# The next rows of x are normalised and turned ahead by VectorE and DMA instead of by TensorE, with some moves at the ends and three small buffers placed last in SBUF

## The chip, the cores and the metric

One core of a Trainium2 chip runs the kernel. A core has five engines with a queue of instructions each: TensorE (PE, matmuls; its weight loads are listed as PEld), VectorE (DVE), ScalarE (ACT), GpSimd (POOL) and SyncE (SP), which here only issues DMAs. The metric is the device time of one execution in microseconds (us), lower is better. A profiled execution gives the trace; its span is the time from its first to its last instruction.

## What is computed

The input `x` has 8 batches of 512 tokens with 512 values, in fp32. The reference, cut to what matters:

```python
xn   = layernorm(x)                                  # over the 512 values
q, k, v = xn @ W_Q[h] + b_Q, xn @ W_K[h] + b_K, xn @ W_V[h] + b_V     # 16 heads of 128
probs = softmax(causal(q @ k.T / sqrt(128)))
s    = sum over h of (probs @ v) @ W_O[h] + b_O
g    = silu(fp8_quant_dequant(xn) @ fp8_quant_dequant(ffn_w).T + ffn_b)
out  = x + s * g
```

The two scales of the quantisation are maxima over the whole normalised input and the whole weight, so statistics of all 8 batches are needed before the first FFN matmul.

## The kernel before

**Numbers.** Every fp32 matmul of the attention is split: an operand a is kept as `a_hi` (rounded to fp32r) and `a_lo` (the rest), and `product` (L357 to L359) issues three matmuls, hi x hi, hi x lo and lo x hi, into one PSUM bank. So each operand is made twice: ScalarE copies the result from PSUM to `_hi` (the `split_` functions), VectorE subtracts to make `_lo` (the `rest_` functions). Weights are split likewise (ScalarE hi, GpSimd lo). The FFN is bf16.

**Loops.** The 8 batches form 4 groups of 2 (`GROUPS`, `GB`). A group's normalised tokens stand transposed in `xT_hi` and `xT_lo`. The 16 heads form 8 pairs per group (`HP`), 32 pairs `n` in all. A pair has four units `k` (batch `b = k // 2` of the group, head `h = k % 2` of the pair), 128 units `u = 4n + k`. In unit u TensorE does the scores of u (`scores_ps`); in units that have one, the FFN matmul of a token tile (`k_ps`, bf16); q of unit u + 1 (`q_ps`); in odd units two output tiles (`o_ps`, `project_out`); k of unit u + 1 (`k_ps`); probabilities times v of unit u - 1 (`weigh_v`, `z_ps`); v (`project_v`, in `q_ps`); in even units the two output tiles here. VectorE takes the row minimum of the negated scores (L1118), makes `q_lo`, `k_lo`, `z_lo` and `v_lo`, adds output tiles to `acc` (L1059), and turns the probabilities by 32x32 blocks (`turn`, L1097) into `turned`. SP stores these to DRAM (`turned_rows`) and loads them back with the blocks regrouped, so that `pT_hi` (ACT, L641) and `pT_lo` (DVE, L1077) are the transposed probabilities that `z_ps` needs one unit later.

**Order.** Every engine's order is written out by hand in `pair` of that engine; semaphores connect them. Pairs 0 to 3 are "early": beside the attention they compute the statistics of the six chunks of x that follow the first group (`beside`, `chunk_stats`, `chunk_peaks`), and quantise the FFN weight in pair 3. Pairs 4 to 6 do two FFN tiles each, later pairs one.

**The change of group.** Pairs 7, 15 and 23 (`next_group`) bring in the next two batches. VectorE normalises the 4 tiles of a batch (L891) at the end of unit 0 and in unit 2 (`normalise_batch`). In units 1 and 3 TensorE transposes them by `front` (L367, 8 transposes of 128x128 ahead of v and 8 behind), through the two banks of `o_ps`. ScalarE makes `xT_hi` (`split_x`), VectorE `xT_lo` (`rest_x`). SP loads the next group's x into `xn` once the transposes of the pair are done. GpSimd finishes the old group's output tiles (`finish`: times the gate, plus x, store) in the pairs around it, with x fetched into the two rows of `xres`.

**Memory.** `least`, `rowsum` and `rowinv` (16 bytes a partition each, placed at steps of 32) stand behind `probs` and in front of `turned`, `pT_hi`, `pT_lo`, `pT_last`, `v_last`, `q_first`, `k_first`, `z_hi`, `z_lo`, `acc`, `gate`, `xres` and the FFN's buffers. So these begin 224 bytes past a multiple of 512, while `xT`, `xn`, the weights, `qk_hi`, `qk_lo`, `v_hi`, `v_lo` and `probs` begin at 128 past one. The lists of `sb(...)` calls set this order.

Of the kernel before, what the change touches and what calls it, by code (L numbers as in the profile page):

```python
# [71 lines left out]
def attention_gated_ffn(nc, x, W_Q, W_K, W_V, W_O, b_Q, b_K, b_V, b_O, ffn_w, ffn_b, out):  # L72
# [6 lines left out]
    ffn_rows = ffn_w.rearrange("(t p) d -> p t d", p=P)  # L79
    turned_rows = nc.dram_tensor("turned_rows", [P, QB * PT_BLOCKS * B], F32).ap()  # L80

    with ExitStack() as ctx:
# [23 lines left out]
        least = sb("least", [TT])  # L106
        rowsum = sb("rowsum", [TT])
        rowinv = sb("rowinv", [TT])
# [24 lines left out]
        peak, peaks = sb("peak", [2]), sb("peaks", [2])  # L133
        scale_xw, inv_xw, half_scale = sb("scale_xw", [2]), sb("inv_xw", [2]), sb("half_scale", [1])
# [14 lines left out]
        last_o_ps = [*o_ps, q_ps, k_ps]  # L149
        z_blocks = z_ps[:].rearrange("p (i a c) -> p a i c", a=QB, c=B)  # L150
# [4 lines left out]
        first_loaded = [sem(f"first_loaded{t}") for t in range(TT)]  # L155
        stats_loaded = [sem(f"stats_loaded{slot}") for slot in range(2)]
# [33 lines left out]
        def over_pairs(eng, pair):  # L190


            for n in range(FFN_PAIR + 1):
                pair(n, early=True)
            with eng.Fori(FFN_PAIR + 1, HP - 1) as n:
                pair(n, twice=True)
            for group in range(GROUPS - 1):
                start = (group + 1) * HP
                pair(start - 1, next_group=group + 1)
                pair(start)  # L200
                pair(start + 1)
                with eng.Fori(start + 2, start + HP - 1) as n:
                    pair(n)
            pair(PAIRS - 1, last=True)
# [22 lines left out]

        def ffn_tile(n, k, early, twice, last):
# [5 lines left out]
            return n if k == (1 if last else 3) else None  # L234

        def quantise_steps(n, k, place, early, twice, last):
# [10 lines left out]
            steps = {(0, "after z"): range(0, 4), (1, "before k"): range(4, 6)}  # L247
# [4 lines left out]
        def _(sp):  # L252
# [34 lines left out]
            def pair(n, early=False, next_group=None, last=False):  # L287
                coming = [held(sp, head(n + 1, h)) for h in range(2)]
                for k in range(4):
                    if not (last and k == 3):  # L290
                        turn(n, k)
                    if early and n == 1 and k == 3:
# [19 lines left out]
                    if early and k % 2 == 1 and STAT_CHUNKS * n + 2 + k // 2 < CHUNKS:  # L312
                        load_chunk(STAT_CHUNKS * n + 2 + k // 2)
                    if next_group is not None and k == 3:
                        sp.wait_ge(x_turned, next_group * GT + GT)
                        for b in range(GB):
                            load_x(b, (next_group * GT + GT if next_group < GROUPS - 1 else TILES - GT) + b * TT)
# [19 lines left out]
            with sp.Fori(FFN_PAIR + 1, HP - 1) as n:  # L337
                pair(n)
            for group in range(GROUPS - 1):
                start = (group + 1) * HP  # L340
                pair(start - 1, next_group=group + 1)
                with sp.Fori(start, start + HP - (1 if group < GROUPS - 2 else 2)) as n:
                    pair(n)
            pair(PAIRS - 2)
# [9 lines left out]
        def _(pe):  # L354
# [6 lines left out]
            def front(b, t, count):  # L361

                pe.wait_ge(xn_ready, count)
                if t >= 2:
                    pe.wait_ge(xT_lo_done, count - 2)
                for kt in range(KT):
                    last = nc.tensor.transpose(o_ps[t % 2][:, kt * P:(kt + 1) * P],  # L367
# [54 lines left out]
            def project_out(b, t, count):  # L422
                if not (isinstance(count, int) and count <= 2):
                    pe.wait_ge(acc_done, count - 2)
                for h in range(2):
# [3 lines left out]
                last.then_inc(o_made, 1)  # L429
# [45 lines left out]
            def pair(n, early=False, twice=False, next_group=None, last=False):  # L475
                first = early and n == 0
                for k in range(4):
# [12 lines left out]
                    if more:  # L490
                        nb, nh = ((k + 1) % 4) // 2, (k + 1) % 2
                        if k == 3:
                            pe.wait_ge(wqk_lo_done, n * 2 + 3)
                        if k == 0:
# [5 lines left out]
                    def out_tiles():  # L500

                        if k == 2:
                            pe.wait_ge(wo_lo_done, n + 1)
                            if next_group is not None:
                                pe.wait_ge(xT_lo_done, next_group * GT + TT)
                        count = n * 8 + (k - 2) * 2
                        z_unit = u - 1 if h == 0 else u - 2
# [17 lines left out]
                    if next_group is not None and h == 1:  # L525
                        base = next_group * GT + b * TT
                        pe.wait_ge(acc_done, n * 8 + 2 * k - 2)
                        for t in range(2):
                            front(b, t, base + t + 1)
                    if not (last and k >= 2):  # L530
# [5 lines left out]
                        if k == 2 and next_group is not None:  # L536
                            pe.wait_ge(xT_lo_done, next_group * GT + TT)
                        pe.wait_ge(qk_lo_done, u * 2 + 3)
                        project_v(1 if k < 2 else 0, h)
# [30 lines left out]
        def _(act):  # L570
# [12 lines left out]
            def split_x(b, t, count):  # L583
                act.wait_ge(x_turned, count)
                tokens = slice(b * SEQ + t * P, b * SEQ + (t + 1) * P)
                nc.scalar.activation(xT_hi[:, :, tokens], o_ps[t % 2][:].rearrange("p (k c) -> p k c", k=KT),
                                     ACT.Copy).then_inc(xT_hi_done, 1)

# [61 lines left out]
            def pair(n, early=False, twice=False, next_group=None, last=False):  # L650
                first = early and n == 0
                for k in range(4):
# [24 lines left out]
                    if chunk is not None:  # L677
# [7 lines left out]
                    front = next_group is not None and h == 1  # L685
# [3 lines left out]
                    if front:  # L689
                        act.wait_ge(quant_step, n * 6 + b)  # L690
                        for t in range(2):
                            split_x(b, t, next_group * GT + b * TT + t + 1)
                    if early and n == FFN_PAIR - 1 and k == 3:
                        square_roots(3, slice(GT, TILES))
                    late = twice
# [7 lines left out]
                    if not (last and k >= 2):  # L703
                        split_v(1 if k < 2 else 0, h, n * 4 + 3 + k)
# [3 lines left out]
                    if front:  # L708
                        for t in range(2, TT):
                            split_x(b, t, next_group * GT + b * TT + t + 1)  # L710
# [17 lines left out]
        def _(pool):  # L728
# [42 lines left out]
            def finish(group, tiles):  # L771

                for tile in tiles:
                    nth = held(pool, group * GT + tile)
                    slot = tile % 2
                    if tile >= 2:

                        wait_apart(pool, out_stored[slot], group * (GT * 8) + (tile // 2) * 16)
                    pool.dma_start(xres[:, slot, :], x_rows[:, ds(nth, 1), :].rearrange("p t d -> p (t d)")).then_inc(xres_loaded, 16)
# [4 lines left out]
                    pool.wait_ge(xres_loaded, nth * 16 + 16)  # L784
                    nc.gpsimd.tensor_tensor(xres[:, slot, :], xres[:, slot, :], acc[:, tile, :], ALU.add).then_inc(final_step, 1)
                    wait_apart(pool, final_step, nth + 1)
                    pool.dma_start(out_rows[:, ds(nth, 1), :].rearrange("p t d -> p (t d)"), xres[:, slot, :]).then_inc(out_stored[slot], 16)

            def pair(n, last=False, group=None, done_group=None):


                if isinstance(n, int) and n == FFN_PAIR:
                    pool.wait_ge(peak_ready, 1)
                    nc.gpsimd.partition_all_reduce(peaks[:], peak[:], P, RMAX).then_inc(peaks_ready, 1)
                    pool.wait_ge(ffn_quant, 1)
# [442 lines left out]
```

## Time and profile before

| | us |
|---|---|
| median of 3 runs | 1971.15 |
| lowest, highest | 1968.56, 1974.52 |
| the profiled execution: its time | 1968.62 |
| its span | 1966.8 |

The rows of the trace come below. In a row of a timeline stand the start and the length in us, engine, line, operation, output<-inputs and shapes; in square brackets the idle time of the engine before it and what released it. Matmuls overlap, so the pace of a run of matmuls is read from starts, not from lengths. Two lines of one name, as `q_ps` for q and for v, differ in shape.

### The profile page before, as it was taken

How to read it: one execution, taken by the hardware profiler on the slowest of the kernel's cores; microseconds unless marked ns; L12 is line 12 of the kernel's file. 1: busy time of each engine (PE TensorE's matmuls, PEld its weight loads, DVE VectorE, ACT ScalarE, POOL GpSimd, SP SyncE). 2: the span in 40 equal slices, each digit the busy share in tenths (PEclk: the TensorE clock that was granted, in tenths of full speed). 3: DMA queues.
4: the chain of work that ended last, by engine and by line, in shares of the span. 5: the costliest groups of instructions: out<-in, count | busy, mean ns of one | idle time of the engine just before them, and what ended most of it. 6: DMA issues, size and time to landing. Idle time of an engine off the chain costs nothing.

```text
span 1966.8 us, 34603 instructions
## 1 busy us (share of the span) xinstructions
PE 1947.5 (99%) x10824; PEld 1694.3 (86%) x10824; DVE 1441.6 (73%) x3390; ACT 1283.4 (65%) x2975; POOL 422.4 (21%) x247
## 2 busy tenths in 40 slices
PE   8999999999999999999999999999999999999997
PEld 7888888888888888888888888888888888888886
DVE  6888877777766766766877667676687776677676
ACT  5777756666666666666666666666666666666564
POOL 1111101211531211122251121111235112211113
PEclk9999999999999999999999999999999999999999
DMA  5654364433754344444465543444446444443433
GB/s 188 188 150 147 114 177 126 123 108 110 231 157 123 116 118 120 126 135 123 119 209 153 137 124 101 120 131 123 134 125 208 138 124 137 122 115 114 136 103 97
DMA packets 215247, 267.86 MB, mean 136 GB/s; under 512 B 14529, under 2 KB 177905, under 8 KB 215153
## 3 DMA queue, kind: packets, MB, share of 16 engines
q1 hardware_dynamic: 210992, 253.05, 45.1%
q0 software_dynamic: 4160, 13.63, 2.1%
q8 instruction: 50, 0.82, 0.2%
q14 instruction: 45, 0.36, 0.1%
HBM read 175.01 MB, written 91.62 MB: 136 GB/s over the span
## 4 chain that ended last, share of the span: by engine, by line
PE 96%; DVE 2%; ACT 1%; DMA 1%; issue 0%; SPq 0%; DVEq 0%; POOL 0%; ACTq 0%
PE q_ps L357 12%; PE q_ps L359 12%; PE q_ps L358 12%; PE o_ps L359 6%; PE o_ps L357 6%; PE o_ps L358 6%; PE k_ps L357 6%; PE k_ps L358 6%; PE k_ps L359 6%; PE z_ps L357 4%; PE z_ps L359 4%; PE z_ps L358 3%; PE scores_ps L357 3%; PE scores_ps L359 3%; PE scores_ps L358 3%; PE k_ps L434 1%
## 5 line engine op out<-in xcount | busy, mean ns | idle before, releaser
L659 ACT ACTIVATE probs<-probs,least 128x128 f32<-128x128 f32 (+3 forms) x512 | 282.7, 553 | 236.3 <-DVE least L1118 233.9
L357 PE MATMUL q_ps<-wv_hi,xT_hi 128*128 128x256 f32 x1016 | 297.6, 293 | 0.0
L359 PE MATMUL q_ps<-wv_hi,xT_lo 128*128 128x256 f32 x1016 | 287.5, 283 | 0.0
L358 PE MATMUL q_ps<-wv_lo,xT_hi 128*128 128x256 f32 x1016 | 287.3, 283 | 0.0
L740 POOL TENSOR_TENSOR wo_lo<-raw_qk,wo_hi 128x1024 fp32r<-128x1024 f32 x32 | 76.8, 2400 | 933.6 <-ACT wo_hi L581 907.3
L740 POOL TENSOR_TENSOR wqk_lo<-raw_qk,wqk_hi 128x1024 fp32r<-128x1024 f32 x64 | 161.9, 2530 | 498.9 <-ACT wqk_hi L573 489.8
L1077 DVE TENSOR_TENSOR pT_lo<-turned,pT_hi 128x512 fp32r<-128x512 f32 x254 | 190.1, 781 | 79.7 <-ACT pT_hi L641 79.6
L675 ACT ACTIVATE probs<-probs,rowinv 128x128 f32<-128x128 f32 (+3 forms) x512 | 245.0, 555 | 0.5 <-DVE rowinv L1128 0.5
L1097 DVE STREAM_TRANSPOSE turned<-probs 128x128 f32<-128x128 f32 x762 | 235.5, 369 | 0.0
L1118 DVE CUSTOM_DVE_ANT_0 probs<-scores_ps,mask 128x128 f32<-128x128 f32 (+3 forms) x512 | 224.0, 486 | 6.7 <-issue 0.2
L357 PE MATMUL q_ps<-xT_hi,wqk_hi 128*128 128x512 f32 x512 | 206.6, 404 | 0.4 <-DVE v_lo L908 0.2
L357 PE MATMUL o_ps<-wo_hi,z_hi 128*128 128x512 f32 x508 | 201.8, 397 | 1.7 <-issue 1.7
L359 PE MATMUL o_ps<-wo_hi,z_lo 128*128 128x512 f32 x508 | 201.4, 397 | 0.0
L908 DVE TENSOR_TENSOR v_lo<-q_ps,v_hi 128x512 fp32r<-128x512 f32 x127 | 87.6, 690 | 154.9 <-ACT v_hi L599 154.8
L358 PE MATMUL o_ps<-wo_lo,z_hi 128*128 128x512 f32 x508 | 200.5, 395 | 0.0
L359 PE MATMUL q_ps<-xT_hi,wqk_lo 128*128 128x512 f32 x512 | 200.2, 391 | 0.0
L358 PE MATMUL q_ps<-xT_lo,wqk_hi 128*128 128x512 f32 x512 | 200.2, 391 | 0.0
L357 PE MATMUL k_ps<-xT_hi,wqk_hi 128*128 128x512 f32 x512 | 199.5, 390 | 0.0
L358 PE MATMUL k_ps<-xT_lo,wqk_hi 128*128 128x512 f32 x512 | 199.4, 389 | 0.0
L359 PE MATMUL k_ps<-xT_hi,wqk_lo 128*128 128x512 f32 x512 | 199.2, 389 | 0.0
L358 PEld LDWEIGHTS q_ps<-wv_lo,xT_hi 128*128 128x128 f32 x1016 | 195.1, 192 | 0.1
L357 PEld LDWEIGHTS q_ps<-wv_hi,xT_hi 128*128 128x128 f32 x1016 | 195.1, 192 | 0.1
(154 smaller groups left out, 4493.0 us busy)
## 6 DMA issues: line engine op xcount, KB each, us to landing
turned_rows<-turned SPq DMA_DIRECT2D x127, 640.0 KB, 2.9
turned<-turned_rows SPq DMA_DIRECT2D x508, 160.0 KB, 3.3
raw_qk<-in_L_attn_W_Q_dram SPq DMA_DIRECT2D x64, 256.0 KB, 3.9
raw_qk<-in_L_attn_W_K_dram SPq DMA_DIRECT2D x64, 256.0 KB, 4.4
raw_v<-in_L_attn_W_V_dram SPq DMA_DIRECT2D x32, 512.0 KB, 5.2
raw_qk<-in_L_attn_W_O_dram SPq DMA_DIRECT2D x32, 512.0 KB, 5.0
xn<-in_L_attn_x_dram SPq DMA_DIRECT2D x9, 1024.0 KB, 9.2
gate<-in_L_attn_x_dram SPq DMA_DIRECT2D x6, 1024.0 KB, 8.2
```

Source lines behind the costliest of these rows:

```text
L357: nc.tensor.matmul(ps, left_hi, right_hi, start=first, stop=False, skip_group_check=True)
L358: nc.tensor.matmul(ps, left_hi, right_lo, start=False, stop=False, skip_group_check=True)
L359: return nc.tensor.matmul(ps, left_lo, right_hi, start=False, stop=last, skip_group_check=True)
L434: last = nc.tensor.matmul(k_ps[:], xq[:, kt, :], ffn_wT[:, kt, :], start=kt == 0, stop=kt == KT - 1)
L659: e = nc.scalar.activation(probs[:, cols], probs[:, cols], ACT.Exp, bias=least[:, i:i + 1], scale=-1.0, accum_out=rowsum[:, i:i + 1])
L675: nc.scalar.activation(probs[:, cols], probs[:, cols], ACT.Copy, scale=rowinv[:, i:i + 1]).then_inc(scaled, 1)
L740: nc.gpsimd.tensor_tensor(lo, raw, hi.bitcast(F32), ALU.subtract).then_inc(done, 1)
L908: nc.vector.tensor_tensor(v_lo[:, b, tiles, :], ps[:].rearrange("p (t e) -> p t e", t=2), v_hi[:, b, tiles, :].bitcast(F32), ALU.subtract) ...
L1077: nc.vector.tensor_tensor(pT_lo[:, :, c0 * B:c1 * B], turned[:, :, c0:c1, :].rearrange("p a x c -> p a (x c)"), pT_hi[:, :, c0 * B:c1 * B] ...
L1097: ins = nc.vector.transpose(block, keys)
L1118: nc.vector.tensor_tensor_reduce(probs[:, cols], scores_ps[:, S_AT[i]:S_AT[i] + (i + 1) * P], mask[:, (TT - 1 - i) * P:], -SCALE, BIG, ALU ...
```

## The change

1. Staging. In 12 units (groups 1 to 3, four halves of two tiles each) VectorE normalises two tiles of the next group's x and turns them by 32x32 blocks into `xres` (`stage_x`); SP stores that to DRAM (`x_staged_rows`) and loads it back into `xn` regrouped (`turn_x`), as for the probabilities. For group 1 these are units 3, 3, 1 and 3 of pairs 4, 5, 6 and 6, for groups 2 and 3 unit 3 of the pairs with n % 8 = 3 to 6. In the pair that changes the group ScalarE and VectorE make `xT_hi` and `xT_lo` from `xn` (`split_staged_x`, `rest_staged_x`, the last two tiles of a group in unit 0 of the next pair); `front` and `normalise_batch` are gone from it. x of the next group is loaded in unit 3 of a group's first two pairs. In that pair two steps of the FFN's quantisation move from unit 1 to 2, and `split_wqk(0)` behind `split_v`.
2. GpSimd's `finish` goes by two tiles, with a function that fetches the two rows of x ahead (`fetch_rows`), and its order against the weight splits changes.
3. Pair 0: the first four transposes go to four PSUM banks (`o_ps0`, `o_ps1`, `q_ps`, `k_ps`); in unit 0 the probabilities are scaled (ACT) and turned (DVE) ahead of `q_hi` and `q_lo`, and v of the second batch goes to `z_ps`; centring and maximum of chunk 0 move from unit 1 to unit 2, and a load of a chunk from unit 1 to 2.
4. Pairs 2 and 3: the maximum over tokens moves from unit 3 of pair 2 to unit 0 of pair 3, and the scales that wait for GpSimd's maximum over partitions from "after max" to "before v" in it.
5. Unit 2 of the last pair: TensorE does the first head of both output tiles before it waits for the last `z_lo`.
6. The three 16-byte buffers stand behind the large ones; those that followed them begin at 128 past a multiple of 512, as the others do.

The pairs that were loops on the engines are written out, except in the last group. The diff, cut to its core:

```diff
+    x_staged_rows = nc.dram_tensor("x_staged_rows", [P, 2 * D], F32).ap()
...
         probs = sb("probs", [P_COLS])
-        least = sb("least", [TT])
-        rowsum = sb("rowsum", [TT])
-        rowinv = sb("rowinv", [TT])
...
+        least, rowsum, rowinv = (sb(c, [TT]) for c in ("least", "rowsum", "rowinv"))
...
+        front_ps = [last_o_ps, [*o_ps, *o_ps]]
...
+        def stage_of(n):
+            m = n % HP
+            if n < HP:
+                halves = {4: {3: 0}, 5: {3: 1}, 6: {1: 2, 3: 3}}
+            else:
+                halves = {3: {3: 0}, 4: {3: 1}, 5: {3: 2}, 6: {3: 3}}
+            return (n // HP + 1, halves[m]) if m in halves else None
...
+            def turn_x(group, b, half):
+                count = (group - 1) * 4 + b * 2 + half
+                sp.wait_ge(x_staged, count + 1)
+                sp.wait_ge(x_back, 16 * QB * count)
+                sp.dma_start(x_staged_rows, xres[:].rearrange("p s d -> p (s d)")).then_inc(x_stored, 16)
+                sp.wait_ge(x_stored, 16 * count + 16)
+                for q in range(QB):
+                    rows = x_staged_rows.rearrange("(a k) (b c) -> k a b c", a=QB, b=QB)[:, :, q, :]
+                    tiles = xn[q * B:(q + 1) * B, b * TT + 2 * half:b * TT + 2 * half + 2, :]
+                    sp.dma_start(tiles.rearrange("p s d -> p (s d)"), rows).then_inc(x_back, 16)
...
                         turn(n, k)
+                    if stage is not None and k in stage[1]:
+                        turn_x(stage[0], stage[1][k] // 2, stage[1][k] % 2)
...
-                    if next_group is not None and h == 1:
-                        base = next_group * GT + b * TT
-                        pe.wait_ge(acc_done, n * 8 + 2 * k - 2)
-                        for t in range(2):
-                            front(b, t, base + t + 1)
...
-                    if next_group is not None and h == 1:
-                        for t in range(2, TT):
-                            front(b, t, base + t + 1)
...
+                        if last and k == 2:
+                            for i in range(2):
+                                project_out(0, i, count + 1 + i, heads=(0,))
+                            pe.wait_ge(z_lo_done, u)
+                            for i in range(2):
+                                project_out(0, i, count + 1 + i, heads=(1,))
+                            return
...
+            def split_staged_x(group, b, tiles):
+                if b == 0:
+                    act.wait_ge(qk_made, group * (HP * 8) - 4)
+                act.wait_ge(quant_step, (group * HP - 1) * 6 + b)
+                act.wait_ge(x_back, (group - 1) * (16 * QB * 4) + (b + 1) * (16 * QB * 2))
+                for t in tiles:
+                    tokens = xT_hi[:, :, b * SEQ + t * P:b * SEQ + (t + 1) * P].rearrange("p k (a c) -> p a k c", a=QB)
+                    nc.scalar.activation(tokens, staged_x(b, t), ACT.Copy).then_inc(xT_hi_done, 1)
...
+                    if next_group is not None and k == 1:
+                        split_staged_x(next_group, 0, (2, 3, 0, 1))
                     if more:
                         split_qk(1, u + 1, next_head)
...
+                    if next_group is not None and k == 3:
+                        split_staged_x(next_group, 1, (2, 3, 0, 1))
...
+            def stage_x(group, b, half):
...
+                for t in range(at, at + 2):
+                    normalise(t, group * GT + t)
+                for i in range(2):
+                    dve.wait_ge(xn_ready, group * GT + at + i + 1)
+                    ins = nc.vector.transpose(x_staging[:, :, i, :, :].rearrange("p q k c -> p k q c"),
+                                              xn[:, at + i, :].rearrange("p (k q c) -> p k q c", q=QB, c=B))
+                ins.then_inc(x_staged, 1)
...
+                if (n, k, place) == (0, 2, "before v"):
+                    chunk_peaks(0, 0)
+                if (n, k, place) == (0, 2, "after v"):
+                    chunk_peaks(0, 1)
...
-                if (n, k, place) == (FFN_PAIR - 1, 3, "before v"):
-                    token_peak()
                 if n == FFN_PAIR:
                     if (k, place) == (0, "after max"):
+                        token_peak()
+                    if (k, place) == (0, "before v"):
                         scales()
-                    if (k, place) == (0, "before v"):
                         quantise_weight(0)
...
+                    if more and not begin:
                         rest_qk(0, u + 1, next_head)
...
                         turn(u)
+                    if begin:
+                        rest_qk(0, u + 1, next_head)
...
+                    stage_part("before k")
+                    if next_group is not None and k == 1:
+                        rest_staged_x(next_group, 0, (2, 3))
```

What the change does to the order of instructions, at three places. TensorE, unit 1 of pair 7 (the first that changes the group), from the end of `z_ps` on; before:

```order
L418 MATMUL z_ps<-pT_last,v_last 128x128
L367 MATMUL o_ps<-ident,xn 128x128 x8
L357 MATMUL q_ps<-wv_hi,xT_hi 128x256
...
L359 MATMUL q_ps<-wv_hi,xT_lo 128x256
L367 MATMUL o_ps<-ident,xn 128x128 x8
L389 MATMUL scores_ps<-k_first,q_first 128x128
```

The two rows of L367 are gone in the changed kernel; the matmuls of v follow `z_ps` at once, and the scores of the next unit follow v. The same holds in unit 3.

VectorE, unit 3 of pair 4, a unit with a staged half, from the turn of the probabilities to `v_lo`; changed:

```order
L1214 STREAM_TRANSPOSE turned<-probs 128x2x4x32 x2
L1142 SCALAR_TENSOR_TENSOR gate<-quant_m,quant_v 128x512
L1176 TENSOR_TENSOR acc<-o_ps,acc 128x512 x2
L977 TENSOR_SCALAR xn<-xn,mv,rstd 128x512 x2
L992 STREAM_TRANSPOSE xres<-xn 128x4x4x32 x2
L1013 SCALAR_TENSOR_TENSOR k_lo<-k_ps,bias,k_hi 128x512
L1200 SCALAR_TENSOR_TENSOR z_lo<-z_ps,bias,z_hi 128x512
L1019 TENSOR_TENSOR v_lo<-q_ps,v_hi 128x512
```

The rows of L977 and L992, four instructions, are new in this unit and stand between the accumulation and `k_lo`; the other rows stood there before in this order.

VectorE, unit 0 of pair 0, from the reciprocal of the row sums on; before, then changed:

```order
L1128 RECIPROCAL rowinv<-rowsum 128x4
L902 SCALAR_TENSOR_TENSOR q_lo<-q_ps,bias,q_hi 128x512
L1097 STREAM_TRANSPOSE turned<-probs 128x4x32
L1097 STREAM_TRANSPOSE turned<-probs 128x2x4x32 x2
...
L902 SCALAR_TENSOR_TENSOR k_lo<-k_ps,bias,k_hi 128x512
```

```order
L1253 RECIPROCAL rowinv<-rowsum 128x4
L1214 STREAM_TRANSPOSE turned<-probs 128x4x32
L1214 STREAM_TRANSPOSE turned<-probs 128x2x4x32 x2
...
L1013 SCALAR_TENSOR_TENSOR q_lo<-q_ps,bias,q_hi 128x512
L1013 SCALAR_TENSOR_TENSOR k_lo<-k_ps,bias,k_hi 128x512
```

The turn of the first probabilities has moved ahead of `q_lo`, which now stands directly before `k_lo`.

## Rows read from the trace of the kernel before

**Rows 1.** The page, busy time of each engine, share of span, instructions.

```profile
PE 1947.5 (99%) x10824; PEld 1694.3 (86%) x10824; DVE 1441.6 (73%) x3390; ACT 1283.4 (65%) x2975; POOL 422.4 (21%) x247
```

**Rows 2.** Windows: length; busy PE, PEld, DVE, ACT, POOL; granted clock, DMA share, GB/s.

```profile
580.00:920.00 340.00, 340.00 (x1889) 296.33 (x1888) 237.03 (x569) 220.26 (x516) 56.72 (x23) 1.00 0.44 123
```

**Rows 3.** The chain of waits in order of time: start, length, what.

```profile
433.14 0.88 PE k_ps L434 x4
...
557.78 0.88 PE k_ps L434 x4
...
617.76 0.88 PE k_ps L434 x4
...
917.62 0.88 PE k_ps L434 x4
...
958.18 0.87 PE o_ps L367 x8
...
1041.33 0.88 PE k_ps L434 x4
...
1401.16 0.88 PE k_ps L434 x4
...
1524.85 0.88 PE k_ps L434 x4
...
1942.26 1.22 DVE acc L1059 x2
```

**Rows 4.** The timeline of VectorE in unit 3 of a steady pair.

```profile
688.21 0.75 DVE L902 SCALAR_TENSOR_TENSOR k_lo<-k_ps,bias,k_hi 128x512 fp32r<-128x512 f32 x1 [1.13 <-ACT k_hi L593]
...
692.25 0.69 DVE L908 TENSOR_TENSOR v_lo<-q_ps,v_hi 128x512 fp32r<-128x512 f32 x1 [1.94 <-ACT v_hi L599]
```

**Rows 5.** Groups of instructions on VectorE: count, busy us, mean ns, idle before.

```profile
L1097 DVE STREAM_TRANSPOSE turned<-probs 128x256 f32<-128x256 f32 x508 | 189.0, 410 | 0.0
...
L1097 DVE STREAM_TRANSPOSE turned<-probs 128x128 f32<-128x128 f32 x254 | 72.4, 285 | 0.0
...
L891 DVE TENSOR_SCALAR xn<-xn,mv,rstd 128x512 f32<-128x512 f32 x32 | 21.5, 735 | 0.1
```

**Rows 6.** The page, DMA issues: count, KB each, us to landing.

```profile
turned_rows<-turned SPq DMA_DIRECT2D x127, 640.0 KB, 2.9
```

**Rows 7.** The timeline of TensorE, waits in pairs 0, 3 and 31.

```profile
47.21 0.50 PE L357 MATMUL z_ps<-pT_hi,v_hi 128*128 128x512 f32 x1 [1.40 <-DVE pT_lo L1077]
...
53.44 0.46 PE L389 MATMUL scores_ps<-k_first,q_first 128*128 128x128 f32 x2 [1.29 <-DVE k_lo L902]
...
210.19 0.50 PE L357 MATMUL z_ps<-pT_hi,v_hi 128*128 128x512 f32 x1 [0.66 <-DVE pT_lo L1077]
...
1939.79 0.47 PE L357 MATMUL o_ps<-wo_hi,z_hi 128*128 128x512 f32 x1 [1.70 <-issue]
```

**Rows 8.** The timeline of VectorE in unit 0 of pair 3.

```profile
207.47 0.16 DVE L960 TENSOR_TENSOR peaks<-peaks 128x1 f32<-128x1 f32 x1 [2.14 <-POOL peaks L794]
```

**Rows 9.** The timeline of TensorE over a steady unit 3.

```profile
681.19 0.39 PE L357 MATMUL o_ps<-wo_hi,z_hi 128*128 128x512 f32 x1
...
684.00 0.40 PE L357 MATMUL k_ps<-xT_hi,wqk_hi 128*128 128x512 f32 x1
...
684.69 0.39 PE L357 MATMUL k_ps<-xT_hi,wqk_hi 128*128 128x512 f32 x1
...
686.73 0.40 PE L357 MATMUL z_ps<-pT_hi,v_hi 128*128 128x512 f32 x1
...
688.47 0.36 PE L357 MATMUL q_ps<-wv_hi,xT_hi 128*128 128x256 f32 x1
...
691.42 0.39 PE L389 MATMUL scores_ps<-k_first,q_first 128*128 128x128 f32 x2
...
692.54 0.40 PE L357 MATMUL scores_ps<-k_hi,q_hi 128*128 128x512 f32 x1
...
693.23 0.39 PE L357 MATMUL q_ps<-xT_hi,wqk_hi 128*128 128x512 f32 x1
```

More of the change, by code:

```diff
@@ L194, in over_pairs @@
                 pair(n, early=True)
-            with eng.Fori(FFN_PAIR + 1, HP - 1) as n:
-                pair(n, twice=True)
+            for n in range(FFN_PAIR + 1, HP - 1):
+                pair(n, twice=True, stage=stage_of(n))
             for group in range(GROUPS - 1):
@@ L201, in over_pairs @@
                 pair(start + 1)
-                with eng.Fori(start + 2, start + HP - 1) as n:
-                    pair(n)
+                if group == GROUPS - 2:
+                    with eng.Fori(start + 2, start + HP - 1) as n:
+                        pair(n)
+                else:
+                    pair(start + 2)
+                    for n in range(start + 3, start + HP - 1):
+                        pair(n, stage=stage_of(n))
             pair(PAIRS - 1, last=True)
@@ L336, in _ @@
                 pair(n, early=True)
-            with sp.Fori(FFN_PAIR + 1, HP - 1) as n:
-                pair(n)
+            for n in range(FFN_PAIR + 1, HP - 1):
+                pair(n, stage=stage_of(n))
             for group in range(GROUPS - 1):
@@ L341, in _ @@
                 pair(start - 1, next_group=group + 1)
-                with sp.Fori(start, start + HP - (1 if group < GROUPS - 2 else 2)) as n:
-                    pair(n)
-            pair(PAIRS - 2)
+                for b in range(GB):
+                    pair(start + b)
+                if group == GROUPS - 2:
+                    with sp.Fori(start + GB, start + HP - 2) as n:
+                        pair(n)
+                    pair(start + HP - 2)
+                else:
+                    pair(start + GB)
+                    for n in range(start + 3, start + HP - 1):
+                        pair(n, stage=stage_of(n))
             pair(PAIRS - 1, last=True)
@@ L473, in turn_ffn_weight, with pair @@
                     last.then_inc(ffn_turned, 1)
-            def pair(n, early=False, twice=False, next_group=None, last=False):
+            def pair(n, early=False, twice=False, next_group=None, last=False, stage=None):
                 first = early and n == 0
@@ L703, in pair @@
                     if not (last and k >= 2):
[L704 removed]
+                        split_v(1 if k < 2 else 0, h, n * 4 + 3 + k, z_ps if begin else q_ps)
                     if k == 2 and not last and late:
@@ L1098, in turn, with pair @@
                 ins.then_inc(turned_done, 1)
-            def pair(n, early=False, twice=False, next_group=None, last=False):
+            def pair(n, early=False, twice=False, next_group=None, last=False, stage=None):
                 first = early and n == 0
@@ L1106, in pair, with stage_part @@
                     gated = ffn_tile(n, k, early, twice, last)
+                    def stage_part(place):
+                        half = staged_half(stage, k, place, twice)
+                        if half is not None:
+                            stage_x(*half)
                     def quantise_part(place):
@@ L1133, in pair @@
                         next_head = head(n + 1, 0) if k == 3 else head(n, (k + 1) % 2)
+                    if more and not begin:
                         rest_qk(0, u + 1, next_head)
@@ L1178, in pair @@
                     if not (last and k >= 2):
[L1179 to L1182 removed]
+                        rest_v(1 if k < 2 else 0, h, n * 4 + 3 + k, z_ps if begin else q_ps)
+                    if early:
+                        beside(n, k, "after v")
                     quantise_part("after v")
[L1184 to L1185 removed]
                     if last and k == 2:
```

177 lines of the change are left out of this document (106 added, 71 removed).

## The prediction

> **What bounds the kernel now.** I read the engine totals first: TensorE is busy for 99% of the span, VectorE for 73%, ScalarE for 65% [rows 1]. Then a window in the middle of a run of equal pairs, 580 to 920 us: there TensorE is busy for all of the 340.00 us, at its full granted clock (1.00 of 2.4 GHz) and with the DMA engines at 0.44 [rows 2]. So outside a few places nothing that other engines do ahead of time is worth anything, and only two kinds of change can shorten the run: fewer or shorter TensorE instructions, or the removal of the stalls that are left. The chain of waits finds them. Its line `PE k_ps L434 x4` is the FFN matmul of a pair, once a pair, and so a clock for pairs: from 557.78 to 617.76 a steady pair takes 59.98 us. The three pairs that change the group are measured with the pair behind each: 433.14 to 557.78 is 124.64 us, 917.62 to 1041.33 is 123.71, 1401.16 to 1524.85 is 123.69 [rows 3]. Two steady pairs are 119.96, so a change of group costs 4.68, 3.75 and 3.73 us, 12.2 in all. The profiled execution took 1968.62 us, 2.5 below the median of the runs (1971.15); I sum on the profiled one and add 2.5 at the end.
>
> **Change of group: TensorE.** The change removes 32 TensorE transposes of each of the three changes of group, in four packs of 8. One pack takes 0.87 us on the chain [rows 3], so 4 x 0.87 = 3.48 us per change and 10.4 in all. The other 12.2 - 10.4 = 1.8 us are waits around them. Removing the transposes is certain to save TensorE 10.4 us, since it is the busy engine; the waits may go or stay, for the transition still has four copies of ScalarE and four subtractions of VectorE in each of its odd units, as before, only reading SBUF instead of PSUM. I take half of them: 11.3, between 10.4 and 12.2.
>
> **The same work elsewhere: VectorE.** What TensorE no longer does, VectorE and DMA do earlier, in 12 units (four per group). Each such unit gets two normalisations and two 32x32-block transposes of 128x512. A normalisation takes 735 ns; it is not new work but moved out of the transition pair. A transpose of 128x512 does not occur before; 128 columns take 285 ns and 256 take 410, so 125 per further 128, and I estimate 660 for 512 [rows 5]. Bounds: 0.41 (no more than the 256-column one) to 0.82 (twice it). Together 2 x 0.735 + 2 x 0.66 = 2.8 us (2.3 to 3.1). They stand between the accumulation of the outputs and `k_lo`. In a steady unit with k = 3 VectorE idles 1.13 us before `k_lo` and 1.94 before `v_lo` [rows 4]. So the first 1.13 us are hidden, `k_lo` ends 1.7 us later, at 690.6 in place of 688.96, and the matmuls that read it, the scores of the next unit, start at 691.42 [rows 9]: 0.8 us to spare. `z_lo` behind it also moves, and by `v_lo` the unit has caught up, because 1.13 + 1.94 is more than 2.8. So these halves cost 0; without the cover at `v_lo` each would cost up to 1.7 us, 12 x 1.7 = 20 us.
>
> **SyncE and the DMA queues.** Each half issues one store of 512 KB and four loads of 128 KB on SP's queue behind the unit's own turn of the probabilities. The store of the probabilities, 640 KB, lands after 2.9 us [rows 6]; the new one carries 4/5 of its bytes. SP is held through the store only, some 3 us plus the issues. What is queued behind it is the loading of weights for two pairs later, and then the next unit's turn, which comes a unit (15 us) after this one. The DMA engines are at 0.44 [rows 2]. Cost 0; a late turn would show at the `z_ps` matmul, the one consumer. GpSimd's new order of the group's finish stands off every path here: 21% busy [rows 1].
>
> **Start, pair 3, end.** In pair 0 the `z_ps` matmuls wait 1.40 us for the first turned probabilities, and the scores 1.29 for `k_lo` [rows 7], 2.7 together. The change scales and turns the probabilities of unit 0 ahead of `q_lo`, and takes the chunk's statistics out of unit 1. The first wait loses the length of one such operation, the second goes, but the second turn is not earlier, and the statistics now lie in units 2 and 3, whose VectorE is about as full. I take half, 1.3, between 0 and 2.7. In pair 3 VectorE stands idle for 2.14 us for GpSimd's maximum [rows 8], and TensorE 0.66 at the `z_ps` behind it [rows 7]. The move fills that idle time; the quantisation of the FFN weight behind it then starts earlier. I take 0.5, between 0 and 2.1. At the end TensorE stands for 1.70 us before an `o_ps` [rows 7]. The change fills it with the heads that are ready, but the chain runs there through VectorE, whose accumulation at 1942.26 is in the chain again [rows 3], so I take 0.1, between 0 and 1.7. Without the placing: 11.3 + 1.3 + 0.5 + 0.1 = 13.2 us, between 10.4 and 18.7.
>
> **The placing.** Three buffers of 16 bytes go from the middle of SBUF to its end: everything allocated behind them, the probabilities turned for V, `z_hi`, `z_lo`, `q_first`, `k_first`, moves by 96 bytes, from 224 to 128 past a multiple of 512, where x, the weights, q, k, v and the probabilities already stand. Does TensorE feel an address? In the steady unit three stages have an operand that moves: `o_ps` (stationary `z`), 681.19 to 684.00, 12 matmuls in 2.81 us or 234.2 ns each; `z_ps` (moving probabilities), 1.74 us; the scores (one of ten), 1.81 us. The stage `k_ps` has no such operand: its last nine, 684.69 to 686.73, go at 226.7 ns each, same shape and same type [rows 9]. If `o_ps` ran at that pace, a unit would save 12 x 7.5 ns = 0.09 us, and 127 units 11.4 us. For it speaks that both stages stream 128x512 and reload the stationary operand every time. Against it: the last three scores, 692.54 to 693.23, read only operands that stand well already and go at 230 ns each, so a slower pace need not come from an address; and no row shows one operand at both places. So 0 from below; from above the three stages at 226.7 instead of 234.2, 3.2% of 2.81 + 1.74 + 1.81 = 6.36, or 0.20 a unit and 26 us. The nearest row is `k_ps`, and I take 11, for `o_ps` alone.
>
> The 234.2 and 226.7 ns occur while the same four engines work. The Trainium skill, "SBUF — State Buffer", section "Who interferes with whom", says that TensorE never waits for another engine's SBUF port; `k_ps` settling beside the same traffic agrees, so by that rule contention is not what lengthens `o_ps`, and if nothing else depends on place either, the sum is 13.2 and not 24.2.
>
> **Rivals.**
> A, the forecast: staging hidden and `o_ps` at the pace of `k_ps`: 11 + 13.2 = 24.2 us, 1968.62 - 24.2 = 1944.4, as a median 1947 (1942 to 1951 with half the bounds of the small terms).
> A+, the scores and `z_ps` settle too: 13.2 + 26 = 39 at most, median 1932; between that and A, about 1930 to 1941. Against it are the scores, as above. (The Trainium skill, "TensorE: Matmul & The Clock Gate", section "Back-to-back issue gap", gives 512/2.4 + 2.5 = 216 ns as the warm pace; the settled fp32r row is at 226.7, so the trace does not agree for this type, and by the page's figure as an estimate `o_ps` would give 28 us.)
> B, the placing does nothing: only 13.2, median 1958 (1952.5 to 1961 by the bounds). For it: 7 ns more in one stage may belong to its PSUM banks or its stationary slices and not to their address.
> C, the staging is not hidden. VectorE is the place: `k_lo` late in 12 units. Above 0.8 us of lateness more than I count, every us costs 12 us. With the placing at nothing, the run is slower than before by 0.3% (5.9 us; about what a measurement of this kernel can tell from no change) when 13.2 + 5.9 = 19.1 us are lost, 1.6 a half, so when a half takes 2.8 + 0.8 + 1.6 = 5.2 us: transposes of 1.9 us each instead of 0.66. Median 1977 and above. A half of 4.2 to 5.2 us brings it within 0.3% of no change. Against it: the price of a transpose by columns in two rows; for it: this one reads and writes in pieces of 32 columns, which no row of this length shows.
> D, the moves at the start turn into waits in units 2 and 3: takes up to 2 us from any of these; inside the ranges.
>
> **Chances.** A 0.45, A+ 0.10, B 0.33, C without change 0.06, C slower 0.06. Faster by over 0.3% (below 1965): A, A+ and B, 0.88; within 0.3%: 0.06; slower: 0.06. The likeliest is A at 1947. From 1937 to 1962 lie A, B and the upper part of A+, about 0.83.
>
> **What would show it.** In the new trace the FFN matmuls of the changes of group must lie within 0.5 us of two steady pairs, with no `o_ps` transpose between. A steady pair says which of A and B holds: 59.98 - 4 x 0.09 = 59.6 for A, 59.98 for B; and twelve `o_ps` in 2.72 us or in 2.81. In the staging units VectorE's `k_lo` must end before the scores start, and TensorE show no stall longer than 0.2 us there; if it names `k_lo` or the `z_ps` of the next unit waits for `pT_lo`, it is C, by VectorE or by SP. I am wrong if the steady pair grows, if stalls appear in units 2 and 3 beyond 2.7 us, or if the transpose takes over 1.2 us.

## The result and the profile after

The changed kernel takes 1943.46 us (median of 4 runs, 1942.44 to 1945.14) against 1970.74 before (4 runs, 1968.56 to 1974.52): ratio 0.9864, 95% interval 0.9848 to 0.9879. Forecast were 1947, between 1937 and 1962. On a second chip it took 1940.69 against 1969.57, ratio 0.9854 (0.9837 to 0.9870). The gain is 27 to 29 us; 24.2 were forecast.

The engine totals of the changed kernel's profiled execution (span 1943.3 us, time 1945.14) answer to [rows 1], the window 580 to 920 us to [rows 2]. Columns as there.

```profile
PE 1925.0 (99%) x10696; PEld 1684.9 (87%) x10728; DVE 1466.1 (75%) x3414; ACT 1283.6 (66%) x2975; POOL 421.9 (22%) x247
...
580.00:920.00 340.00, 339.59 (x1886) 297.39 (x1891) 249.75 (x583) 224.76 (x523) 58.98 (x24) 1.00 0.45 134
```

TensorE is still the bound, and its busy time is 22.5 us shorter; VectorE's is 24.5 us longer, which cost nothing: from the starts of the scores, the pairs with a staged half (11 to 14) take 59.57 to 59.58 us, as those without (8 to 10) do. The FFN matmuls, once a pair, are the clock for pairs as in [rows 3]. In this trace the record of one of the four is missing each time, so the rows count three; differences between starts hold. The timeline of TensorE in the changed kernel:

```profile
431.05 0.81 PE L490 MATMUL k_ps<-ffn_wT,xq 128*128 128x512 bf16 x3
...
550.21 0.81 PE L490 MATMUL k_ps<-ffn_wT,xq 128*128 128x512 bf16 x3
...
609.78 0.81 PE L490 MATMUL k_ps<-ffn_wT,xq 128*128 128x512 bf16 x3
...
1384.50 0.81 PE L490 MATMUL k_ps<-ffn_wT,xq 128*128 128x512 bf16 x3
...
1503.64 0.81 PE L490 MATMUL k_ps<-ffn_wT,xq 128*128 128x512 bf16 x3
```

A steady pair is 609.78 - 550.21 = 59.57 us, 0.41 less than before. The first change of group with the pair behind it is 119.16, the third 119.14: two steady pairs to 0.02 us, where it was 124.64 and 123.69. And a steady unit 3, which answers to [rows 9]:

```profile
1685.79 0.39 PE L412 MATMUL o_ps<-wo_hi,z_hi 128*128 128x512 f32 x1
...
1688.51 0.39 PE L412 MATMUL k_ps<-xT_hi,wqk_hi 128*128 128x512 f32 x1
...
1691.23 0.39 PE L412 MATMUL z_ps<-pT_hi,v_hi 128*128 128x512 f32 x1
```

The twelve matmuls of `o_ps` take 2.72 us, as many as the twelve of `k_ps`; before they took 2.81. In the even units, where they stand behind the narrower matmuls of v, they take 2.75 in place of 2.81.

A unit with a staged half, in the timeline of VectorE, answers to [rows 4], and the scores that read its `k_lo`, in that of TensorE, stand below it:

```profile
736.68 1.28 DVE L1176 TENSOR_TENSOR acc<-o_ps,acc 128x512 f32<-128x512 f32 x2
737.88 1.90 DVE L977 TENSOR_SCALAR xn<-xn,mv,rstd 128x512 f32<-128x512 f32 x2
739.70 1.29 DVE L992 STREAM_TRANSPOSE xres<-xn 128x512 f32<-128x512 f32 x2
740.92 0.71 DVE L1013 SCALAR_TENSOR_TENSOR k_lo<-k_ps,bias,k_hi 128x512 fp32r<-128x512 f32 x1
741.55 0.73 DVE L1200 SCALAR_TENSOR_TENSOR z_lo<-z_ps,bias,z_hi 128x512 fp32r<-128x512 f32 x1
743.29 0.69 DVE L1019 TENSOR_TENSOR v_lo<-q_ps,v_hi 128x512 fp32r<-128x512 f32 x1 [1.01 <-ACT v_hi L664]
```

```profile
742.46 0.39 PE L444 MATMUL scores_ps<-k_first,q_first 128*128 128x128 f32 x2
```

`k_lo` ends at 741.63, 0.83 us before the scores. The idle time before `k_lo` is used up, and half of that before `v_lo`: the half is hidden.

**The two ends.** One thing was not in the forecast. In this execution the clock falls at the start. The wait of TensorE for the bias rows and one in the last pair, from its timeline, and the windows around them (columns as in [rows 2]; the last but two is the granted clock):

```profile
14.38 0.34 PE L504 MATMUL z_ps<-ident,quant_v 48*128 48x48 f32 x1 [2.67 <-DMA quant_v<-in_L_attn_b_V_dram]
...
1924.36 0.50 PE L412 MATMUL z_ps<-pT_hi,v_hi 128*128 128x512 f32 x1 [2.28 <-DVE pT_lo L1194]
```

```profile
11.50:14.40 2.90, 0.23 (x3) 0.02 (x1) 2.13 (x5) 1.77 (x3) 1.95 (x1) 0.90 1.17 299
14.40:20.00 5.60, 5.60 (x16) 4.59 (x17) 3.06 (x9) 1.29 (x2) 4.72 (x2) 0.50 1.05 389
...
1922.30:1924.30 2.00, 0.00 (x0) 0.00 (x0) 1.46 (x4) 2.00 (x6) 0.30 (x1) 1.00 0.34 131
1924.30:1928.30 4.00, 3.94 (x17) 3.80 (x18) 1.38 (x4) 1.77 (x4) 3.50 (x4) 0.63 0.00 0
```

The first four tiles now leave TensorE through four banks without a wait between them, so all waiting that was spread lies in one piece of 2.67 us ahead of the bias rows, which come when their DMA comes. From 14.4 to 20 us TensorE then runs at 0.50 of its clock, the lower of its two levels (1.2 of 2.4 GHz): 16 matmuls in 5.6 us. The first scores start at 31.08 us, against 28.07 before. At the end the same: two waits of before, 1.70 us [rows 7] and one of 1.19 at the same `z_ps`, have become one of 2.28, and the clock is 0.63 in the four us behind it. The trace of before has 1.00 in both places, of which two windows:

```profile
16.00:18.00 2.00, 2.00 (x10) 1.65 (x9) 1.97 (x7) 0.10 (x1) 2.00 (x2) 1.00 1.05 389
...
1949.70:1951.70 2.00, 2.00 (x18) 1.86 (x16) 0.22 (x2) 0.87 (x2) 1.62 (x3) 1.00 0.00 0
```

### The profile page after: what moved, and what is told of

It reads as the page before. It is cut to its first block, busy times and chain, and to the rows that moved or that the text cites. A ratio compares the mean times of both kernels' runs of the same rounds, so it can differ in the third digit from the quotient of the medians.

```text
span 1943.3 us, 32013 instructions
## 1 busy us (share of the span) xinstructions
PE 1925.0 (99%) x10696; PEld 1684.9 (87%) x10728; DVE 1466.1 (75%) x3414; ACT 1283.6 (66%) x2975; POOL 421.9 (22%) x247
## 4 chain that ended last, share of the span: by engine, by line
PE 96%; DVE 1%; DMA 1%; ACT 1%; SPq 1%; issue 0%; DVEq 0%; ACTq 0%
PE q_ps L412 12%; PE q_ps L413 12%; PE q_ps L414 12%; PE k_ps L412 6%; PE k_ps L413 6%; PE o_ps L412 6%; PE k_ps L414 6%; PE o_ps L413 6%; PE o_ps L414 6%; PE z_ps L414 4%; PE z_ps L412 4%; PE z_ps L413 4%; PE scores_ps L412 3%; PE scores_ps L414 3%; PE scores_ps L413 3%; PE z_ps L473 1%
## 5 line engine op out<-in xcount | busy, mean ns | idle before, releaser
L1214 DVE STREAM_TRANSPOSE turned<-probs 128x128 f32<-128x128 f32 x762 | 241.2, 373 | 0.6 <-ACT probs L741 0.5
```

The costliest lines, as they stand in the source:

```text
L1214: ins = nc.vector.transpose(block, keys)
```

## The experiments

**The placing, by itself and undone.** The kernel before with the three small buffers moved (first), and the changed kernel with them back in their old place (second):

```diff
-        least = sb("least", [TT])
-        rowsum = sb("rowsum", [TT])
-        rowinv = sb("rowinv", [TT])
...
+        least, rowsum, rowinv = (sb(c, [TT]) for c in ("least", "rowsum", "rowinv"))
```

> The kernel before with the three 16-byte buffers moved to the end of SBUF and nothing else. Theory (TensorE feels where the operands of o_ps and z_ps begin): a steady pair goes from 59.98 to 59.57 us as in the changed kernel, 128 units x 0.1 = 12 to 13 us in all, so about 1958 against 1971; the changes of group still cost 3.7 us each and more. Rival (the steady pair became shorter because loops were written out or work was moved): the steady pair stays at 59.98 and the time at 1971.

> The changed kernel with the three small buffers back in front of the turned probabilities. Theory: the steady pair is 59.98 us again, the time 12 to 13 us above the changed kernel, about 1956; what is left against before, some 14 us, is the staging and the ends. Rival: the time stays at 1943 and the steady pair at 59.57.

Measured: the placing alone 1957.17 against 1969.57, ratio 0.9938 (0.9922 to 0.9955), 12.4 us. Without the placing 1954.62, ratio 0.9921 (0.9907 to 0.9935), 15.0 us below before and 13.9 above the changed kernel on the same chip. The FFN matmuls in the timelines of TensorE, placing alone and then old placing:

```profile
1576.31 0.81 PE L432 MATMUL k_ps<-ffn_wT,xq 128*128 128x512 bf16 x3
...
1635.89 0.81 PE L432 MATMUL k_ps<-ffn_wT,xq 128*128 128x512 bf16 x3
```

```profile
1571.54 0.81 PE L492 MATMUL k_ps<-ffn_wT,xq 128*128 128x512 bf16 x3
...
1631.51 0.81 PE L492 MATMUL k_ps<-ffn_wT,xq 128*128 128x512 bf16 x3
```

59.58 us a pair with it and 59.97 without, in either kernel. The rival (loops written out) is out, as the kernel before still has its loops: 96 bytes of address are worth 0.4 us a pair.

**The ends.** Transposes of the identity fill the two gaps:

```diff
+            keep_warm(20)
             pe.wait_ge(bias_loaded, 48)
...
                     if h == 1 and not first or k == 3:
                         out_tiles()
+                    if last and k == 3:
+                        keep_warm(18, k_ps)
```

> The changed kernel with 20 transposes of the identity by TensorE behind the first four tiles (in the gap of 2.7 us before the bias is turned) and 18 more in the last pair's last unit ahead of z_ps (in a gap of 2.4 us), into banks that nobody reads. In the trace of the changed kernel the granted clock is 0.50 from 14.4 to about 21 us and from 1925 to 1928.9 us, each time behind a gap in which TensorE did nothing; the kernel before has neither. Theory (the gaps cost the clock): the clock stays at 1.00 in both places, the first scores start at about 28.1 us in place of 31.08, the end comes some 1.5 us sooner after the last scores, 4 to 5 us in all. Rival (the clock falls there for another reason, or the transposes delay what follows): no change or up to 1 us longer.

> The changed kernel as it is, on the same chip as the three others: 1943 and a ratio near 0.986; it is what they are compared with.

Measured: 1940.53 us with the transposes (ratio 0.9848, 0.9832 to 0.9864) and 1940.69 without (0.9854). That is no gain in the median, and the forecast of 4 to 5 us missed. The reason stands in the second profile of the changed kernel: there the clock did not fall, though the gap was nearly as long. TensorE's timeline at the bias rows, and the windows:

```profile
14.04 0.26 PE L504 MATMUL z_ps<-ident,quant_v 48*128 48x48 f32 x1 [2.38 <-DMA quant_v<-in_L_attn_b_V_dram]
```

```profile
14.40:20.00 5.60, 5.60 (x28) 4.73 (x28) 3.82 (x11) 2.22 (x4) 4.75 (x2) 1.00 1.05 386
```

28 matmuls in the same 5.6 us, and the first scores at 27.77 us. Over the ten profiled executions that have the changed start without the extra transposes (this one, the first of the changed kernel, the old placing, and those below), the gap was 1.41 to 2.67 us and the clock fell in it or behind it in four, with gaps of 1.80, 1.89, 1.96 and 2.67; it did not in others with 2.07, 2.35 and 2.38. At the end it also fell in four of the ten, behind gaps of 2.2 to 2.3 us that the other six have too. So the fall is a matter of the execution, not of the kernel alone. Where it comes, the first scores start at 29.16 to 31.08 us against 27.77 here, and the end from the last scores on is 25.8 to 26.0 us long in place of 24.9. The runs with the extra transposes spread from 1940.23 to 1941.37, those without from 1940.32 to 1943.28, which is what removing such a lottery would look like, but four runs each do not show it.

**Which address matters.** Four kernels with padding. The first two move everything from the turned probabilities on, the third `z_hi` and what follows, the fourth all large buffers:

```diff
+        pad = sb("pad", [16])
         turned = sb("turned", [QB, PT_BLOCKS, B])
```

```diff
+        pad = sb("pad", [32])
         turned = sb("turned", [QB, PT_BLOCKS, B])
```

```diff
+        pad = sb("pad", [24])
         z_hi, z_lo = sb("z_hi", [GB, 2, SEQ], F32R), sb("z_lo", [GB, 2, SEQ], F32R)
```

```diff
+        pad = sb("pad", [96])
         xT_hi = sb("xT_hi", [KT, GB * SEQ], F32R)
```

> The changed kernel with 64 bytes of padding in front of the turned probabilities: what stands behind begins at 192 past a multiple of 512. If a start at a multiple of 64 is enough: steady pair 59.57 us as in the changed kernel, twelve o_ps in 2.72 us. If multiples of 128 or more count: 59.98 and 2.81, as before (224 past).

> The changed kernel with 128 bytes of padding there: 256 past a multiple of 512. If multiples of 64 or 128 are enough: steady pair 59.57 us. If only the remainder of the operands ahead (128 past a multiple of 512) or multiples of 512 count: about 59.98.

> The changed kernel with 96 bytes of padding directly in front of z_hi: z_hi, z_lo and what follows them begin at 224 past a multiple of 512 again, the turned probabilities and the first q and k stay at 128. Theory (each matmul feels its own operand, o_ps its stationary one): o_ps is at 234 ns a matmul again, z_ps keeps its new pace, and the steady pair is 4 x 0.08 = 0.3 us longer than the changed kernel's, 59.9. Rival (what counts is z_ps, or something behind z): o_ps stays at 227 and the pair at 59.57 to 59.65.

> The changed kernel with 384 bytes of padding ahead of all large buffers, so that these begin at multiples of 512 and not at 128 past one. If 128 past is as good as 0: steady pair 59.57 us. If a row of 512 bytes counts for the operands too (x, weights, q, k): shorter still, by up to some ns in each of 80 matmuls a unit.

Measured, one run each: 1951.75, 1951.82, 1949.05 and 1940.43 us. Neither 64 nor 128 is a good step: what stands at 192 or at 256 past a multiple of 512 is slow while the rest stands at 128, and at 0 it is fast when all stands at 0. The starts of `o_ps`, `k_ps` and `z_ps` in a steady unit 3, in TensorE's timeline, for offset 256, `z` alone at 224, and all at 0:

```profile
1691.57 0.40 PE L413 MATMUL o_ps<-wo_hi,z_hi 128*128 128x512 f32 x1
...
1694.36 0.40 PE L413 MATMUL k_ps<-xT_hi,wqk_hi 128*128 128x512 f32 x1
```

```profile
1689.75 0.39 PE L413 MATMUL o_ps<-wo_hi,z_hi 128*128 128x512 f32 x1
...
1692.56 0.40 PE L413 MATMUL k_ps<-xT_hi,wqk_hi 128*128 128x512 f32 x1
...
1695.29 0.39 PE L413 MATMUL z_ps<-pT_hi,v_hi 128*128 128x512 f32 x1
```

```profile
1681.31 0.39 PE L413 MATMUL o_ps<-wo_hi,z_hi 128*128 128x512 f32 x1
...
1684.03 0.39 PE L413 MATMUL k_ps<-xT_hi,wqk_hi 128*128 128x512 f32 x1
```

`o_ps` takes 2.79, 2.81 and 2.72 us. With `z` alone moved, it has the pace of before, the pair is 59.87 us: three quarters of the placing's gain are `o_ps`. So it was expected if each matmul feels the place of its own operand, but it would be the same if both operands counted. And an address of 256, a multiple of more, is nearly as bad as 224. That spoke for the second reading: not where an operand begins, but whether the two operands of a matmul begin alike. The last placing tests it. It moves `wo` together with `z`, so that these two agree at 224, while x (at 128) and the weights of q and k (at 224) no longer do:

```diff
+        pad = sb("pad", [24])
         wo_hi, wo_lo = sb("wo_hi", [2, D], F32R), sb("wo_lo", [2, D], F32R)
```

> The changed kernel with 96 bytes of padding directly in front of wo_hi: x, its halves and the weights of v stay at 128 past a multiple of 512, all buffers from wo_hi on (wo, the weights of q and k, q, k, v, probabilities, z) begin at 224. So wo and z, the two operands of o_ps, agree again, and x and the weights of q and k, the two operands of q_ps and k_ps, do not. Theory 1 (what counts is whether the two operands of a matmul begin at the same remainder by 512): o_ps stays at 228 ns a matmul, k_ps and q_ps go to 232 or more, 24 matmuls a unit by 6 to 9 ns, so the pair is 0.6 to 0.9 us longer, 60.2 to 60.5. Theory 2 (each operand's own remainder counts, 0 and 128 are good): o_ps is at 234 too, and the pair at 60.5 to 60.8. Rival (only z counts): pair 59.9, k_ps at its old pace.

```profile
1702.12 0.39 PE L413 MATMUL o_ps<-wo_hi,z_hi 128*128 128x512 f32 x1
...
1704.86 0.40 PE L413 MATMUL k_ps<-xT_hi,wqk_hi 128*128 128x512 f32 x1
...
1707.67 0.40 PE L413 MATMUL z_ps<-pT_hi,v_hi 128*128 128x512 f32 x1
```

The two stages have changed places: `o_ps` takes 2.74 us with `z` at 224, its last seven matmuls at 227 ns each, and `k_ps`, 2.72 to 2.75 in every other kernel here, takes 2.81. The pair is 60.30 us, within theory 1's 60.2 to 60.5, the time 1963.1. So for these streams of 128x512 it is the agreement of the two operands that sets the pace; theory 2 and the rival are out.

Three things stay open. The starts that were slow differ by 64, 96 or 128 bytes; no run has a difference of 256, so agreement by 256 bytes would fit as well as by 512. `z_ps` does not follow the reading: it takes 1.73 us in the changed kernel, 1.71 with the probabilities at 256 and v at 128, and 1.73 with both at 224. (Its pieces of the probabilities begin at steps of 128 bytes inside their buffer, so they do not all begin alike.) And why TensorE feels it, no run here shows.

**The cover of the staging.** One and three more transposes in each of the 12 halves, into the same place as the first (with a wait of VectorE for itself between them):

```diff
+                dve.wait_ge(xn_ready, group * GT + at + 1)
+                for i in range(3):
+                    dve.wait_ge(again, ((group - 1) * 4 + b * 2 + half) * 3 + i)
+                    nc.vector.transpose(x_staging[:, :, 0, :, :].rearrange("p q k c -> p k q c"),
+                                        xn[:, at, :].rearrange("p (k q c) -> p k q c", q=QB, c=B)).then_inc(again, 1)
+                dve.wait_ge(again, ((group - 1) * 4 + b * 2 + half + 1) * 3)
                 for i in range(2):
```

> The changed kernel with one more transpose of a staged tile in each of the 12 halves (the first tile is turned into the same place twice): about 0.7 to 0.8 us more of VectorE ahead of k_lo. In the changed kernel's trace k_lo of such a unit ends 0.83 us before the scores that read it start. Theory (0.8 us of cover): no stall or one of 0.1 us, the time within 1.5 us of the changed kernel. Rival (the cover is already used up, by SP or by z_lo): up to 12 x 0.7 = 8 us more.

> The changed kernel with three more such transposes in each of the 12 halves, 2.1 to 2.4 us more of VectorE ahead of k_lo. Theory (0.83 us of cover, then every us costs a us): a stall of 1.3 to 1.6 us before the scores behind each staged half, 12 times, 15 to 19 us more than the changed kernel, about 1957. Rival (the cover is larger, as TensorE could wait elsewhere): less than 6 us.

Measured, one run each: 1943.24 and 1959.28 us. With one more, the scores behind a staged half start 0.06 us later and the first of them take 0.08 longer, 1.5 us over all: the theory's stall of 0.1 us. The time is 2.6 us above 1940.69 and not within 1.5, since 1.1 us more lie at the end, where the clock fell, and 0.4 in one unit of pair 15 that was also 0.24 longer in the first profiled execution of the changed kernel. With three more, the scores wait for `k_lo`; VectorE's timeline, then TensorE's:

```profile
741.85 2.19 DVE L994 STREAM_TRANSPOSE xres<-xn 128x512 f32<-128x512 f32 x3
744.07 1.30 DVE L999 STREAM_TRANSPOSE xres<-xn 128x512 f32<-128x512 f32 x2
745.30 0.71 DVE L1020 SCALAR_TENSOR_TENSOR k_lo<-k_ps,bias,k_hi 128x512 fp32r<-128x512 f32 x1
```

```profile
746.16 0.46 PE L445 MATMUL scores_ps<-k_first,q_first 128*128 128x128 f32 x2 [1.38 <-DVE k_lo L1020]
```

2.2 us more of VectorE became a wait of 1.4 us of TensorE: 0.8 us of cover, as the rows say. A half costs more than the wait, 1.6 us with the first scores behind it (0.9 in the one half that stands in a unit 1). 12 x 1.6 = 19 us were expected by the longer end of the theory, 18.6 came.

## Why the prediction was right, and where it was off

The sum can be checked on the second profile of the changed kernel, in which the clock stayed up (span 1938.5), against the span of before (1966.8). Taken from the starts of the scores of each pair, with 0.40 us a pair for the placing:

| term | forecast | measured |
|---|---|---|
| changes of group | 11.3 (10.4 to 12.2) | 12.2 |
| start, pairs 0 to 2 | 1.3 (0 to 2.7) | 1.9 |
| pair 3 | 0.5 (0 to 2.1) | 1.1 |
| end | 0.1 (0 to 1.7) | 0.5 |
| placing | 11 (0 to 26) | 12.6 |
| sum | 24.2 | 28.3 |

**Changes of group.** The waits went with the transposes; I had counted half of them. Two pairs there are now two steady pairs.

**Staging.** Estimated were 660 ns for a transpose of 128x512 and 0.8 us to spare at `k_lo`; measured 683 ns in the mean of 24 and 0.83. That the two spares agree is in part luck: the two normalisations took 1.90 us and not the 1.47 counted, and VectorE was done with the accumulation 4.5 us before the scores and not 4.3 as before. The two experiments bear the 0.8 out: one more transpose costs next to nothing, three cost what goes beyond it. The rival C, lateness at `k_lo`, is right as a mechanism, but begins only with more work of VectorE than the change puts there.

**Placing.** `o_ps` came to the pace of `k_ps` as forecast for A, but in full only in the odd units: 0.09 us there and 0.06 in the even ones, 0.29 a pair and not 0.36. `z_ps`, `k_ps` and v gave the other 0.1, a hundredth of a us a unit each or less, so the pair came out as forecast (59.6, measured 59.57) and the term is 12.6 and not 11. That it came out is partly luck, as it stood at 0 for B with a chance of 0.33 and its reason was not the right one. I wrote that operands "stand well" at 128 past a multiple of 512; no place was good or bad by itself in these runs, and the move helped since it brought `z` to where `wo` already was. And the objection that the last scores are slow with operands that stand well shows nothing. These run at 231 to 233 ns in the mean in every kernel here, whatever the placing, but they are only three behind a change of shape: `q_ps` behind them begins with four matmuls of 230 to 235 ns, in the mean of the changed kernel's steady even units, before it settles at 227.

The rule of the Trainium skill that I weighed ("SBUF — State Buffer", section "Who interferes with whom": TensorE waits for no other engine's port) is not contradicted, as the other engines do the same in all these kernels. The same section lists two read ports of TensorE, one for the moving operand and one for loading weights, independent of each other. Here the pace of a stream of both depends on how their addresses relate, 227 against 232 to 234 ns a matmul; where page and measurement differ in this, the measurement decides. That the ports are the reason, no run here shows.

**Start.** The wait for the first turned probabilities fell from 1.40 us [rows 7] to 0.35, that of the scores for `k_lo` is gone, and a new wait of 0.58 stands at the next `z_ps`, since the second turn is no earlier, as I had counted. The size was off by 0.6 us. What I had not seen is the gap ahead of the bias rows and what the clock does behind it. In the execution that was profiled first it cost 3 us at the start and 1 at the end, which is why the sum of that execution (23.5 us between the spans) is below that of the second.

**Pair 3 and the end.** VectorE's idle time of 2.14 us [rows 8] is filled and the wait of 0.66 gone. Unit 0 is 1.3 us shorter, and the units behind it gave little of that back. So the term was sized too small, and one part of it shows in the starts: the wait of 0.66 us lengthened the way from `k_ps` over the first `z_ps` by 0.93. A matmul starts 0.23 us behind another and is 0.39 long [rows 9], and a wait undoes that overlap; so the idle time in a row is less than the wait costs. The three more transposes show the same, 1.38 us idle and 1.6 lost. At the end the last unit's `o_ps` begin earlier, and the chain runs on through VectorE as forecast.

## What to carry to other kernels

Where TensorE is busy for 99%, read the pace of each stage from starts, and compare stages of one shape: a stage that never comes to the pace of its neighbour can be worth more than all the stalls (here 12.6 us, against 15.7 for the other terms together, 10.4 of them transposes that went), since it comes back in every unit. When large buffers are placed, let the two operands of a stream of wide matmuls begin at the same remainder by 512 bytes, and put small buffers behind them; an offset that all shared cost nothing here (128 against 0). Work that is moved to an idle engine is free up to the slack at the first instruction behind it that another engine waits for, so read that slack from the rows and not from the engine's share of busy time.

## What the runs showed of the hardware

With fp32r matmuls of 128x512 whose stationary operand is loaded anew each time, the stream settles at 227 ns a matmul if both operands begin at the same remainder by 512 (both at 128, both at 0; at 224 it was 2.74 us for twelve, behind a slow stage), and stays at 232 to 234 ns if they differ by 64, 96 or 128 bytes. A difference of 256 was not run. In or behind gaps of TensorE of 1.80 to 2.67 us its clock fell to the lower level in four executions, and with gaps of 2.07 to 2.38 us it did not in three others of nearly the same kernel.
